# Rounding the first own tile on GpSimd, SiLU by blocks and an earlier square-root table in a cross-attention and retention kernel

### What does this kernel compute?

```python
# x, ctx: (4 positions, 512 tokens, 512)
def fp8_qdq(x):                                    # one scale for the whole tensor
    scale = 448.0 / max(amax(abs(x)), 1e-12)
    return clip(x * scale, -448, 448).astype(float8_e4m3fn).astype(f32) / scale
x = x + einsum('bmk,bkn->bmn', fp8_qdq(layernorm(x)), fp8_qdq(ctx)) + mask
h = layernorm(x)                                   # recurrent over the 4 positions l
h = silu(h_prev * conv_w[:, 0] + h * conv_w[:, 1]) # h_prev: position l-1, zero for l = 0
q, k, v, g = silu(h @ Wq), h @ Wk, h @ Wv, h @ Wg  # 16 heads; q, k turned (rotary)
# router: v @ router_w picks one of 2 routes per head; scores weigh q, choices mask q.k
o = tril(q_exp @ k_exp.T * HDK ** -0.5) @ v
o = (o - mean(o)) / sqrt(var(o) + 1e-5)            # per head of 32
x = x + (silu(g) * o) @ Wout
```

### Which lines change?

The first own tile is rounded by three GpSimd operations (`round_own_first`) in place of two on VectorE; its copy out of PSUM follows the first context rounding on ScalarE, and its two scalings go from ScalarE to VectorE. GpSimd adds the mask right behind its summing trees. Chunk 4 takes its means from `bn_stats`. Position 0 of y is SiLU straight from the transposes, a block of 128 at a time, and the projections, taps and transposes wait by blocks. The inverse root of position 2 goes from ScalarE and VectorE to GpSimd, the table load for the last root stands ahead of the last squares, and the last block of the last g projection stands behind two transposes.

```diff
-    MOMENTS, PAIRS, TREES = (0, 1), (4,), (3, 5, 6, 7)
+    MOMENTS, TREES = (0, 1, 4), (3, 5, 6, 7)
...
+            def silu_first():
+                act.wait_ge(s_taps, 16)
+                for k in range(K):
+                    if k % 2 == 0:
+                        act.wait_ge(s_xnT, k // 2 + 1)
+                    nc.scalar.activation(y[:, 0, k, 0:TOK], xnT(k, 0, 1), ACT.Silu, scale=taps[:, k, 1:2]).then_inc(s_y[0], 1)
...
-            take_own(0, ((0, 1.0),), s_xqe)
-            take_own(0, ((1, 2.0), (2, -2.0)), s_xqs)
             act.wait_ge(s_sc, 1)
             ctx_z_round(0)
+            take_own(0)
             ctx_z_round(1)
...
             nc.scalar.activation(silu_warm[:, :], mhalf[:, 0:1], ACT.Silu)
+            silu_first()
             tap_here(0)
-            silu_y(0)
             silu_y(1)
...
             tap_here(1)
-            silu_y(2)
+            silu_y(2, 0, 2)
+            silu_y(2, 2, 4)
...
             take_g(2)
-            take_g(3)
             take_zT(0)
             take_zT(1)
+            take_g(3)
+            nc.scalar.activation(root_warm[:, :], half[:, :], ACT.Sqrt)
             square_o(3, 1)
-            nc.scalar.activation(root_warm[:, :], half[:, :], ACT.Sqrt)
-            root_heads(2)
-            root_heads(3)
+            root_last_heads()
...
             ctx_max(6)
-            round_up(0)
-            round_down(0)
             link(ctx_max(7))
...
             ctx_c_round(0)
+            scale_own(0)
             ctx_a_round(1)
...
-            weigh(3)
             head_squares(2, 1)
             gate(2, 1)
+            weigh(3)
+            norm(2, 1)
             head_squares(3, 1)
             gate(3, 1)
-            invert_root(2)
-            norm(2, 1)
-            invert_root(3)
+            invert_last_root()
             norm(3, 1)
...
+            def round_own_first():
+                pool.wait_ge(s_val, 1)
+                floored = tree[:, 0, :, :].rearrange("p a n -> p (a n)")
+                link(nc.gpsimd.tensor_scalar(floored, mag[:, 0, :], HUGE, LEAST_MAGIC, ALU.min, ALU.max))
+                link(nc.gpsimd.tensor_tensor(val[:, 0, :], val[:, 0, :], floored, ALU.add))
+                nc.gpsimd.tensor_tensor(xq[:, 0, :], val[:, 0, :], floored, ALU.subtract).then_inc(s_xq, 1)
+
+            for t in range(OWN):
+                pool.wait_ge(s_mask, t + 1)
+                nc.gpsimd.tensor_tensor(xm[:, t, :], xm[:, t, :], X[:, t, :], ALU.add).then_inc(s_xm, 1)
             pool.wait_ge(s_const, 1)
             pool.wait_ge(s_vpe, 1)
...
+            round_own_first()
             pool.wait_ge(s_routes, 16)
...
-            for t in range(OWN):
-                pool.wait_ge(s_mask, t + 1)
-                nc.gpsimd.tensor_tensor(xm[:, t, :], xm[:, t, :], X[:, t, :], ALU.add).then_inc(s_xm, 1)
...
+            head_powers(0, 2)
+            head_powers(2, 1)
...
-            keep_warm(36)
-            turn_own(0)
+            keep_warm(48)
             pe.wait_ge(s_cmax, 1)
             nc.tensor.matmul(ps_amax_c[:, 0:P], cmax1[:, :].broadcast_to([P, P]), ident[:, :],
                              start=True, stop=True).then_inc(s_gc, 1)
+            turn_own(0)
             keep_warm(24)
...
-            keep_on(14)
+            keep_on(5)
...
-            project_g(3)
+            project_g(3, (0, 1, 2))
             turn_z(0)
             turn_z(1)
+            project_g(3, (3,))
```

More of the change, by code:

```diff
@@ L33, in xattn_ffn_kernel @@
     UP = 2.0 ** 20
+    HUGE = 3.0e38
     LEAST_MAGIC = 1.5 * 2.0 ** -6 * UP
-    MOMENTS, PAIRS, TREES = (0, 1), (4,), (3, 5, 6, 7)
+    MOMENTS, TREES = (0, 1, 4), (3, 5, 6, 7)
     TREE_END = 128
@@ L153, in xattn_ffn_kernel @@
         s_centred, s_W, s_wve = sem("s_centred"), sem("s_W"), sem("s_wve")
-        s_x1, s_var2, s_rstd2, s_xn, s_xnT, s_tap, s_conv, s_y = (sem(f"s_{n}") for n in ("x1", "var2", "rstd2", "xn", "xnT", "tap", "conv", "y"))
+        s_x1, s_var2, s_rstd2, s_xn, s_xnT, s_tap, s_conv = (sem(f"s_{n}") for n in ("x1", "var2", "rstd2", "xn", "xnT", "tap", "conv"))
+        s_y = [sem(f"s_y{l}") for l in range(L)]
         s_route, s_cnt, s_same, s_pick, s_weight, s_x1h = (sem(f"s_{n}") for n in ("route", "cnt", "same", "pick", "weight", "x1h"))
@@ L218, in _ @@
                     act.wait_ge(s_xmax, n - 2)
-                if c in MOMENTS + PAIRS:
-                    act.wait_ge(s_own, (MOMENTS + PAIRS).index(c) + 1)
+                if c in MOMENTS:
+                    act.wait_ge(s_own, MOMENTS.index(c) + 1)
                 elif c in TREES:
@@ L248, in _, with take_own @@
                                      bias=nb[:, 1, t:t + 1], scale=rs[:, 1, t:t + 1]).then_inc(s_val, 1)
-            def take_own(t, factors, done):
+            def take_own(t):
                 act.wait_ge(s_xqT, t + 1)
-                for i, factor in factors:
-                    ins = nc.scalar.activation(xqT[:, i, t, :], ps_xq[t][:, 0:K * P // 2].bitcast(bf16), ACT.Copy, scale=factor)
-                ins.then_inc(done, 1)
+                nc.scalar.activation(xqT[:, 0, t, :], ps_xq[t][:, 0:K * P // 2].bitcast(bf16), ACT.Copy).then_inc(s_xqe, 1)
             def ctx_z_round(l):
@@ L262, in take_wv, with silu_y @@
                 nc.scalar.activation(Wv[:, u // 2, u % 2, :], ps_wv[u % 4][:, 0:2 * BLOCK], ACT.Copy).then_inc(s_wve, 1)
+            def silu_first():
[4 more added lines that the diff above has]
+                    nc.scalar.activation(y[:, 0, k, 0:TOK], xnT(k, 0, 1), ACT.Silu, scale=taps[:, k, 1:2]).then_inc(s_y[0], 1)
             def tap_here(t):
-                act.wait_ge(s_taps, 16)
-                act.wait_ge(s_xnT, t + 1)
                 for k in range(K):
-                    nc.scalar.activation(conv[:, t, k, :], xnT(k, 2 * t, 2 * t + 2), ACT.Copy,
+                    if k % 2 == 0:
+                        act.wait_ge(s_xnT, 2 * t + k // 2 + 1)
+                    first = 1 if t == 0 else 2
+                    nc.scalar.activation(conv[:, t, k, (first - 2 * t) * TOK:P], xnT(k, first, 2 * t + 2), ACT.Copy,
                                          scale=taps[:, k, 1:2]).then_inc(s_tap, 1)
[L272 to L277, removed]
+            def silu_y(l, first=0, end=K):
+                act.wait_ge(s_conv, 1 if l == 1 else 1 + end // 2)
+                nc.scalar.activation(y[:, l // 2, first:end, rows(l % 2)], conv[:, l // 2, first:end, rows(l % 2)],
+                                     ACT.Silu).then_inc(s_y[l], 1)
             def take_qk(l):
@@ L300, in square_o, with root_last_heads @@
                 nc.scalar.activation(osq[:, first:first + n, :], o[:, first:first + n, :], ACT.Square).then_inc(s_osq, n)
-            def root_heads(l):
-                act.wait_ge(s_hvar, l)
-                nc.scalar.activation(hroot[:, l, :], hvar[:, l, :], ACT.Sqrt, scale=1.0 / HDV, bias=eps[:, :]).then_inc(s_hroot, 1)
+            def root_last_heads():
+                act.wait_ge(s_hvar, 3)
+                nc.scalar.activation(hroot[:, 3, :], hvar[:, 3, :], ACT.Sqrt, scale=1.0 / HDV, bias=eps[:, :]).then_inc(s_hroot, 1)
             def take_zT(l):
@@ L318, in _ @@
             ctx_z_round(3)
-            take_own(1, ((0, 1.0),), s_xqe)
+            take_own(1)
             nc.scalar.activation(silu_warm[:, :], mhalf[:, 0:1], ACT.Silu)
+            silu_first()
             tap_here(0)
-            silu_y(0)
             silu_y(1)
@@ L391, in moments @@
                 nc.vector.tensor_scalar(ssq[:, tiles], mv[:, :, 1], float(D), None, ALU.mult)
[L393 to L400, removed]
             def end_tree(n):
@@ L412, in _ @@
             end_tree(0)
-            pair_sums(4)
+            moments(4)
             x_max(2)
@@ L443, in round_down @@
             def round_down(t):
-                dve.wait_ge(s_half, t + 1)
+                dve.wait_ge(s_half, 1)
                 nc.vector.scalar_tensor_tensor(out=xq[:, t, :], in0=mag[:, t, :], scalar=LEAST_MAGIC,
@@ L470, in ctx_c_round, with scale_own @@
                                         ALU.min, ALU.max, saturate=False).then_inc(s_ctx_c, 1)
-            def scale_own():
-                dve.wait_ge(s_xqe, 2)
+            def scale_own(t):
+                dve.wait_ge(s_xqe, t + 1)
                 for i, factor in ((1, 2.0), (2, -2.0)):
-                    ins = nc.vector.tensor_scalar(xqT[:, i, 1, :], xqT[:, 0, 1, :], factor, None, ALU.mult)
+                    ins = nc.vector.tensor_scalar(xqT[:, i, t, :], xqT[:, 0, t, :], factor, None, ALU.mult)
                 ins.then_inc(s_xqs, 1)
@@ L508, in convolve @@
                                                          op0=ALU.mult, op1=ALU.add)
-                ins.then_inc(s_conv, 1)
+                    if k == K - 1 or t and k % 2:
+                        ins.then_inc(s_conv, 1)
             def turn(l):
@@ L587, in gate, with invert_last_root @@
                                         ALU.mult).then_inc(s_og, n)
-            def invert_root(l):
```

(33 more changed lines are left out.)

### What does the profiler show before the change?

The page is one execution under the profiler, slowest core; times in us unless marked ns, Lnnn a source line. Parts: engine busy times, 40 slices in busy tenths (PEclk is TensorE's granted clock), DMA queues, the critical chain, the costliest instruction groups (busy, mean ns, idle before and its releaser), DMA issues. The chain is left out here.

```text
span 92.5 us, 1293 instructions; the slowest of 8 cores (91.1 to 92.5 us)
## 1 busy us (share of the span) xinstructions
PE 55.2 (60%) x436; PEld 35.5 (38%) x436; DVE 69.5 (75%) x139; ACT 47.0 (51%) x111; POOL 20.5 (22%) x35
## 2 busy tenths in 40 slices
PE   0000000590002970279999759999799999796980
PEld 0000000210002960169949634556466666431540
DVE  1028853998999999959987899953999999975220
ACT  6004669596870083069999866026527115474100
POOL 0000054888000338400000100020320893000000
PEclk9999999999999999755899999999999999999999
DMA  1989999999999997998400000022000000000131
GB/s 23 276 198 274 308 315 302 277 238 377 390 372 267 276 298 272 317 340 322 170 14 0 0 0 0 7 67 46 0 0 0 7 0 0 0 0 0 55 115 57
DMA packets 3639, 13.84 MB, mean 150 GB/s; under 512 B 817, under 2 KB 1457, under 8 KB 2481
## 3 DMA queue, kind: packets, MB, share of 16 engines
q1 hardware_dynamic: 3634, 13.77, 47.6%
HBM read 12.98 MB, written 0.52 MB: 146 GB/s over the span
## 5 line engine op out<-in xcount | busy, mean ns | idle before, releaser
L233 ACT ACTIVATE squares<-X,nmean 128x512 f32<-128x512 f32 x16 | 11.2, 714 | 7.9 <-DVE nmean L390 6.6
L731 PE MATMUL bank<-mask_row,ones 1*64 1x512 f32 x8 | 3.7, 1066 | 17.2 <-DMA mask_row<-in_mask 17.2
L378 DVE TENSOR_REDUCE cmax<-craw 128x1 f32<-128x1024 f32 x8 | 9.4, 1211 | 0.5 <-DMA craw<-in_ctx 0.5
L372 DVE TENSOR_REDUCE xmax<-squares 128x2 f32<-128x1024 f32 x8 | 9.5, 1208 | 0.3 <-ACT squares L233 0.3
L809 PE MATMUL bank<-Wqk,y 128*64 128x256 f32 x64 | 7.7, 382 | 1.5 <-ACT y L277 1.5
L675 POOL TENSOR_TENSOR tree<-X 128x512 f32<-128x512 f32 x4 | 5.3, 1326 | 13.8 <-DMA X<-in_x 13.8
L257 ACT ACTIVATE ctx_z<-craw,sc 128x2048 fp8e4<-128x2048 f32 x4 | 7.8, 1997 | 0.7 <-DVEq L461 0.7
L731 PEld LDWEIGHTS bank<-mask_row,ones 1*64 1x64 f32 x8 | 0.8, 213 | 18.4 <-issue 18.4
L809 PE MATMUL bank<-Wv,y 128*64 128x264 f32 x64 | 7.7, 388 | 0.0
L809 PE MATMUL bank<-Wg,y 128*64 128x256 f32 x64 | 7.1, 379 | 0.0
L743 PE MATMUL bank<-ident 128*128 128x128 bf16 x60 | 6.8, 314 | 0.0
(11 more groups left out here) (124 smaller groups left out, 119.1 us busy)
## 6 DMA issues: line engine op xcount, KB each, us to landing
X<-in_x SPq DMA_DIRECT2D x3, 1024.0 KB, 13.7
craw<-in_ctx SPq DMA_DIRECT2D x4, 512.0 KB, 20.3
craw<-in_ctx SPq DMA_DIRECT2D x2, 1024.0 KB, 20.2
X<-in_x SPq DMA_DIRECT2D x2, 512.0 KB, 6.4
Wvt<-in_w_v_turned SPq DMA_DIRECT2D x1, 1024.0 KB, 22.6
Wqk<-in_w_qk SPq DMA_DIRECT2D x1, 1024.0 KB, 23.3
Wg<-in_w_g SPq DMA_DIRECT2D x1, 1024.0 KB, 22.2
Wo<-in_w_o SPq DMA_DIRECT2D x1, 1024.0 KB, 23.5
```

The lines of the kernel that those rows point to most:

```text
L233: ins = nc.scalar.activation(squares[:, n % 3, i % PARTS, :], X[:, i, :], ACT.Square, bias=nmean[:, i:i + 1], accum_out=None if c in MOMEN ...
L372: nc.vector.tensor_reduce(xmax[:, c * PARTS:(c + 1) * PARTS], squares[:, n % 3, :, :], AX, ALU.max).then_inc(s_xmax, 1)
L378: return nc.vector.tensor_reduce(cmax[:, h:h + 1], craw[:, h // 2, h % 2 * width:(h % 2 + 1) * width], AX, ALU.max, apply_absolute_value=True)
L731: ins = nc.tensor.matmul(ps_mask[l // 2][rows(l % 2), :], ones[:, 0:TOK], mask_row[:, l, :], start=True, stop=True)
```

### What were the times without the change?

| | |
|---|---|
| median of 3 runs | 94.33 us (94.12 to 94.44) |
| profiled execution | 94.32 us, span of the slowest core 92.5 us (cores 91.1 to 92.5) |
| VectorE busy | 69.5 us, 75% of the span |
| TensorE matmul busy | 55.2 us, 60% |
| ScalarE busy | 47.0 us, 51% |
| GpSimd busy | 20.5 us, 22% |
| granted TensorE clock, mean of cores | 0.96 to 1.00 |

### Did it help?

The edit saved 4.7% of the run time.

The changed kernel took 89.91 us (median of four runs, 89.62 to 90.23) against 94.38 us for the kernel before in the same rounds: a ratio of 0.9525, 95% interval 0.9479 to 0.957. That is 4.5 us faster, where 3 us were predicted and 90.4 us was the low end of the range.

What follows compares the result with a forecast made beforehand. The prediction took VectorE to bound the kernel up to 41.6 us, with the last maximum of ctx waiting behind roundings. 94.3 - 2.9 + 0.7 - 0.2 - 0.7 = 91.2, stated as 91.4 us for unseen waits, range 90.4 to 92.7.

Steps and rivals of the forecast that it cites:

- The last maximum of ctx 2.9 us sooner: Before the scale of ctx: with both roundings off VectorE, the last of eight maxima starts about 2.9 us sooner.
- The prediction's way to the other side: First own tile: GpSimd's passes take over 10 us instead of 4, ScalarE stands, about 95.0 us; slower given 0.05.
- 0.7 us given back before the first x1: After the scale of ctx: own-tile copy between ScalarE's context roundings, two scalings on VectorE; about 0.7 us lost.
- SiLU of position 0 by blocks: First projection: starts about a microsecond earlier, but VectorE's context roundings pace what follows; 0.2 us counted, mostly for halved waits.
- 0.2 us, mostly for the halved waits of the second tile: Work by blocks: 0.2 us gained, mostly from the second tile's halved waits, little from the earlier first projection.
- VectorE's context roundings pace all that follows: Behind the first projection: VectorE's context roundings, not this projection, set the pace, so only 0.2 us was counted.
- 0.7 us for the tail: At the end: earlier table load (1.28 us) and position 2's powers on GpSimd gain 0.7 us.
- TensorE's row projection as a floor: At the end: the row projection then fills TensorE, so only 0.7 us of the tail's gain was counted.
- 0.2 us for waits not seen beforehand: Whole kernel: allowance for unseen waits, raising the forecast from the sum of 91.2 us to 91.4 us.

### Why was the prediction wrong: direction and mechanism right, three terms mis-sized?

The main cause of the gain is that the last maximum of ctx no longer waits behind the rounding of the first own tile on VectorE: from the maximum of x to the scale of ctx the kernel before took 11.88 us and the changed one 8.85 (medians of the cores). These 3.03 us have three parts. With nothing but GpSimd's mask adds moved ahead in the kernel before, the stretch was 10.49 us, since the two rounding passes fell from 1.36 and 1.63 us on its slowest core (2.77 together in the median of the cores) to 0.68 and 0.69: 1.39 us were GpSimd's adds beside them. With the whole change but the passes back on VectorE the stretch was again 10.49 us and the kernel took 91.17 us, at a ratio of 0.9705 to the kernel before where the whole change has 0.9525. Of these 1.64 us, 1.33 are the passes themselves with their gaps. The last 0.31 are the matmul that brings the maxima of the partitions together: it took 0.80 us on every core of the kernel before, and 0.49 on six cores of the changed one. Those six cores show a granted clock of 1.00 (2.4 GHz) for TensorE when it starts, and core 2, where it still took 0.80, shows 0.50 (1.2 GHz). What kept the higher level on the six was not tried: the change also puts 48 unread matmuls ahead of that matmul in place of 36, but so has the kernel with the passes back, where it took 0.80 us on seven cores.

- **The last maximum of ctx 2.9 us sooner, with the rounding off VectorE.** Right in mechanism: 2.72 us, and 3.03 with the 0.31 of that matmul, which the prediction did not have; that the whole comes out so near its 2.9 is in part luck. It took the passes' 2.99 us whole and did not see that nearly half of it was contention. GpSimd's three passes took 0.61, 1.26 and 1.26 us, 3.3 in all, and ended 3.0 us ahead of ScalarE's copy. The prediction's way to the other side, GpSimd passes of over 10 us and a time of about 95 us, did not come near.
- **0.7 us given back before the first x1, for a copy put between ScalarE's context roundings and two scalings put on VectorE.** Too much: 0.35. The copy (0.58 us) does delay the first attention matmul, but in the kernel before that matmul waited for TensorE on six of the eight cores already: it came 4.04 to 4.72 us behind the scale by core, now 4.52 on seven cores. VectorE's two scalings, 0.49 us, end before TensorE needs them.
- **SiLU of position 0 by blocks, a first projection about a microsecond sooner, and nothing gained by it as VectorE paces what follows.** Right: counted from the first x1, the first projection starts about 1.2 us sooner, and yet the second x1 comes 10.39 us after the first in both kernels, paced by VectorE.
- **0.2 us, mostly for the halved waits of the second tile.** Too small: 0.74. The convolution starts behind two transposed blocks and not four (4.82 us from the second x1 to 4.54), and the third position's projection of q and k starts on half of its y (8.69 us from that convolution to the first g projection, now 8.23). The prediction let VectorE's context roundings pace all that follows and gave the 0.2 no working; behind the second x1 they are over, and TensorE had stood idle there for 0.52 us waiting for y. It is not the earlier first projection that pays here: the transposes of the second tile start 3.34 us after the second x1 in both kernels. With only the part up to the first x1 changed the two stretches kept the old 4.82 and 8.69 us; with the blocks too, but the old tail, they had the new 4.54 and 8.23.
- **0.7 us for the tail, where the table load for the square root leaves the chain.** Too small: 1.12, of which 0.39 is the last g block behind the two transposes and 0.73 the wait for the norm of position 2. The prediction took TensorE's row projection as a floor that would eat the rest; but the whole of TensorE's list there moved up, as every input now came just in time: it waited 0.81 us for that norm before and 0.03 now. With the old tail put back into the changed kernel the time was 90.78 us, ratio 0.9667, and that wait 1.02 us: the root of position 2 stood behind the table load of 1.28 us. How much of it is the early load was not told apart; with only the load put back late, the powers on GpSimd and the new orders still brought some 0.6 us on the four cores where it can be read.
- **0.2 us for waits not seen beforehand.** The stretches show none.

The waits of TensorE that the two later parts ended, in the timeline of the kernel before (slowest core; in brackets the idle time before and what ended it):

```profile
65.59 1.95 PE L809 MATMUL bank<-Wqk,y 128*64 128x256 f32 x16 [0.52 <-ACT y L277]
...
80.90 2.80 PE L860 MATMUL bank<-Wo,X 128*64 128x512 f32 x12 [0.58 <-issue]
84.50 0.44 PE L849 MATMUL bank<-ident,X 128*128 128x128 f32 x2 [0.81 <-DVE X L596]
```

And the same three places in the changed kernel, where the last g block now fills the second:

```profile
62.30 1.90 PE L819 MATMUL bank<-Wqk,y 128*64 128x256 f32 x16
...
77.16 2.80 PE L869 MATMUL bank<-Wo,X 128*64 128x512 f32 x12
79.98 0.44 PE L858 MATMUL bank<-ident,X 128*128 128x128 f32 x2
```

In sum 2.69 (3.03 less 0.35, and 0.01) + 0.74 + 1.12 = 4.55 us, where 2.2 + 0.2 + 0.7 less 0.2 were forecast. The step that failed is the pricing of the two later parts: each was cut down by a floor on one engine, without looking at the idle time of the other at that place. The give-back priced at twice its size adds to it.

The Trainium skill, "SBUF — State Buffer", section "Who interferes with whom", states that a VectorE instruction with two inputs in SBUF contends with a GpSimd instruction that reads SBUF, and that a reduction on this chip does not. The traces agree on both: the two-input passes took about twice their time beside the adds, and the maxima took 1.21 us with or without GpSimd's passes beside them. The Trainium skill, "ScalarE: Activation LUTs", section "What ACT_TABLE_LOAD costs", gives about 1283 ns for a table load and a drain of about 1380 ns on top; the traces show 1.28 us for the load and no such drain, as ScalarE's next operation starts within 0.02 us of its end.

### What carries over to other kernels?

When one engine's pass takes twice what the same pass takes elsewhere in the same trace, look at what another engine does beside it: here moving that neighbour brought nearly half of the gain at this place before any work was moved. Price each part of a change by the idle time that it ends on the engine that paces the stretch, and check it from landmark to landmark on every core; a floor on an engine is no floor if the whole list of that engine moves up. A wait for four blocks where the first consumer needs one or two is worth splitting just where the consumer stands idle. When a part is priced by taking it out, see first whether the clock is the same in both runs: a matmul at the lower level can pass for a part of the work.

### What did the runs show that I had not expected?

The contention also made the cores unequal: from the maximum of x to the scale of ctx they took 11.43 to 12.26 us in the kernel before and 10.49 on all eight with only the mask adds moved. In the changed kernel they took 8.85 on six cores and 9.16 on the two whose matmul on the way took 0.80 us in place of 0.49. The slowest core sets the time. One of VectorE's short operations pays too: a `tensor_scalar` of 128x16 that took 0.16 us before took 0.63 us in the changed kernel, where the mask adds now run beside it (the stretch up to the maximum of x).

The power of 128x8 on GpSimd took 2.73 us, hardly less than the 2.93 of 128x16, so that VectorE waited 0.42 us for it. VectorE's longest two-input products ran beside it; whether they or the operation itself are the reason was not tried.

TensorE's clock made the changed kernel's slowest core. This is the stretch view of core 2 (time, TensorE busy, granted clock, DMA share, GB/s):

```profile
30.00:34.00 4.00, 3.80 (x47) 1.00 0.95 307
34.00:36.60 2.60, 0.01 (x1) 0.85 0.81 182
36.60:38.00 1.40, 1.40 (x10) 0.50 0.84 309
38.00:40.00 2.00, 2.00 (x22) 0.50 1.02 385
40.00:42.00 2.00, 2.00 (x12) 0.50 1.03 369
42.00:44.00 2.00, 2.00 (x17) 0.84 0.99 307
```

It had finished its unread matmuls at 33.8 us, idled 2.79 us, and was granted the lower level, 0.50 (1.2 GHz), until about 42 us; core 0 idled 1.62 us and kept 1.00. The length of the idling alone does not explain it: cores 4 and 5 idled 2.95 and 2.91 us there and kept 1.00, and why core 2 fell and they did not stays open. On core 2 the 24 unread matmuls took 2.77 us and the sixteen centring matmuls 3.23, on core 0 1.50 and 2.02, and the first attention matmul came 5.23 us after the scale in place of 4.52. Core 2 had the earliest maximum of x of all, and yet its span was the longest, 88.1 us against 87.9 on the next core.
